# Layer-0 attention in another order on TensorE, ACT and DVE, with the last batch's softplus chain in two halves

## The edit

TensorE: from batch 1 on the x projection (`project_x`) comes behind the four energies and not ahead of them, and the first input projection of the next batch ahead of dt 0 and 1. ACT: silu (`gated`) of a batch moves from the end of the batch before to behind the copy of q, and the copy of xd behind the exponentials; in the last batch the chain exp, ln, exp, square runs for pieces 0 and 1 and then for 2 and 3. DVE: the four softplus pieces of a batch move into the next one (before and after the copy of k, and behind the scaling of the probabilities); one convolution moves into the layer norm's wait for rstd, the two last ones behind the first two residuals; in the last batch two softplus pieces come ahead of the residuals.

```diff
--- before.py
+++ after.py
@@ -371,7 +371,7 @@
         jobs = [f"in0_{c}" for c in range(DC)]
         for b in range(NB):
             ins = [f"in{b + 1}_{c}" for c in range(DC)] if b + 1 < NB else [None] * DC
-            jobs += [f"xd{b}", f"dt{b}_0", f"dt{b}_1", ins[0], f"dt{b}_2", ins[1], f"dt{b}_3", ins[2], ins[3]]
+            jobs += [f"xd{b}", ins[0], f"dt{b}_0", f"dt{b}_1", f"dt{b}_2", ins[1], f"dt{b}_3", ins[2], ins[3]]
         jobs = [(j, "act") for j in jobs if j]
         side = Ring(sem, "l3p", (6, 7), jobs + [(f"spare{k}", None) for k in range(len(jobs) % 2)])
         in_proj_in, conv_in = early["in_proj_in"], early["conv_in"]
@@ -460,13 +460,16 @@
                 for job, w in (("q", wq), ("k", wk)):
                     ring.wait_for(pe, b, free=job)
                     ring.fill(product(pe, bank(job), [(w[:, c, :], ctx_t[b][:, c, :]) for c in range(CC)]))
-                project_x(b)
+                if b == 0:
+                    project_x(b)
                 for m in range(ST):
                     ring.wait_for(pe, b, free=f"e{m}", drained=["q", "k"])
                     ring.fill(product(pe, bank(f"e{m}"), [(qt[:, m * P:(m + 1) * P], kt[:])]))
+                if b > 0:
+                    project_x(b)
+                project_in(b + 1, 0)
                 project_dt(b, 0)
                 project_dt(b, 1)
-                project_in(b + 1, 0)
                 project_dt(b, 2)
                 pe.wait_ge(probs_ready, (b + 1) * ST)
                 for n in range(ST):
@@ -520,25 +523,25 @@
                 act.activation(magnitude[:, b % 2, c, :], bank(job, side), ACT.Abs, bias=dt_b[:, c:c + 1]).then_inc(sign_split, 1)
                 side.drain(act.activation(relu[:, b % 2, c, :], bank(job, side), ACT.Relu, bias=dt_b[:, c:c + 1]), job)
 
-            def small_exp(b):
-                for c in range(DC):
+            def small_exp(b, pieces):
+                for c in pieces:
                     if b > 0:
                         act.wait_ge(dt_ready, (b - 1) * DC + c + 1)
                     act.wait_ge(sign_split, b * DC + c + 1)
                     act.activation(small[:, c, :], magnitude[:, b % 2, c, :], ACT.Exp, scale=-1.0).then_inc(exp_done, 1)
 
-            def logarithm(b):
-                for c in range(DC):
+            def logarithm(b, pieces):
+                for c in pieces:
                     act.wait_ge(exp_done, b * DC + c + 1)
                     act.activation(magnitude[:, b % 2, c, :], small[:, c, :], ACT.Ln, bias=two[:, 0:1]).then_inc(ln_done, 1)
 
-            def inverse(b):
-                for c in range(DC):
+            def inverse(b, pieces):
+                for c in pieces:
                     act.wait_ge(ln_done, b * DC + c + 1)
                     act.activation(ratio[:, c, :], magnitude[:, b % 2, c, :], ACT.Exp, scale=-1.0).then_inc(ratio_exp, 1)
 
-            def squares(b):
-                for c in range(DC):
+            def squares(b, pieces):
+                for c in pieces:
                     act.wait_ge(ratio_done, b * DC + c + 1)
                     act.activation(magnitude[:, b % 2, c, :], ratio[:, c, :], ACT.Square).then_inc(squared, 1)
 
@@ -552,27 +555,38 @@
                 xt_drain(act, "act", g, ring, b, xt)
                 ring.wait_filled(act, b, "q")
                 ring.drain(act.activation(qt[:], bank("q"), ACT.Identity, bias=bias[:, 0:1]), "q")
-                take_xd(b)
+                if b > 0:
+                    gated(b)
+                if b == 0:
+                    take_xd(b)
                 for m in range(ST):
                     act.wait_ge(max_ready, b * ST + m + 1)
                     ring.drain(act.activation(probs[:, m, :], bank(f"e{m}"), ACT.Exp, bias=neg_max[:, m:m + 1],
                                               accum_out=total[:, m:m + 1]), f"e{m}")
+                if b > 0:
+                    take_xd(b)
+                pad(b + 1, 0)
                 signs(b, 0)
                 signs(b, 1)
-                pad(b + 1, 0)
                 signs(b, 2)
                 for n in (0, 2):
                     ring.wait_filled(act, b, f"pt{n}")
                     copy(act, "act", ring, f"pt{n}", probs_t[:, n, :], bank(f"pt{n}"))
                 pad(b + 1, 1)
                 signs(b, 3)
-                small_exp(b)
-                pad(b + 1, 2)
-                logarithm(b)
-                pad(b + 1, 3)
-                inverse(b)
-                squares(b)
-                gated(b + 1)
+                if b < NB - 1:
+                    small_exp(b, range(DC))
+                    pad(b + 1, 2)
+                    logarithm(b, range(DC))
+                    pad(b + 1, 3)
+                    inverse(b, range(DC))
+                    squares(b, range(DC))
+                else:
+                    for pieces in ((0, 1), (2, 3)):
+                        small_exp(b, pieces)
+                        logarithm(b, pieces)
+                        inverse(b, pieces)
+                        squares(b, pieces)
 
         @blk.vector
         def _(dve):
@@ -620,8 +634,12 @@
                 convolve(0, c)
             for b in range(NB):
                 xt_drain(dve, "dve", g, ring, b, xt)
+                if b > 0:
+                    softplus(b - 1, 0)
                 ring.wait_filled(dve, b, "k")
                 ring.drain(dve.tensor_scalar(kt[:], bank("k"), bias[:, 1:2], None, ALU.add), "k")
+                if b > 0:
+                    softplus(b - 1, 1)
                 for m in range(ST):
                     ring.wait_filled(dve, b, f"e{m}")
                     dve.tensor_reduce(neg_max[:, m:m + 1], bank(f"e{m}"), AX.X, ALU.max,
@@ -635,27 +653,35 @@
                     dve.wait_ge(inv_ready, b * ST + m + 1)
                     dve.tensor_scalar(probs[:, m, :], probs[:, m, :], inv[:, m:m + 1], None,
                                       ALU.mult).then_inc(probs_ready, 1)
-                convolve(b + 1, 0)
+                if b > 0:
+                    softplus(b - 1, 2)
+                    softplus(b - 1, 3)
+                else:
+                    convolve(b + 1, 0)
                 for n in (1, 3):
                     ring.wait_filled(dve, b, f"pt{n}")
                     copy(dve, "dve", ring, f"pt{n}", probs_t[:, n, :], bank(f"pt{n}"))
                 if b > 0:
-                    softplus(b - 1, 2)
-                    softplus(b - 1, 3)
+                    convolve(b + 1, 0)
                 if b == NB - 1:
                     ring.wait_for(dve, 0, drained=[f"out{ST - 1}"])
                 if b == 0:
                     dve.wait_ge(early["x_in"], 16)
-                ln.vector(dve, b, (b + 1) % NB, lambda: ring.wait_filled(dve, b, "xt3"))
-                convolve(b + 1, 1)
-                convolve(b + 1, 2)
+
+                def xn_free(b=b):
+                    convolve(b + 1, 1)
+                    ring.wait_filled(dve, b, "xt3")
+
+                ln.vector(dve, b, (b + 1) % NB, xn_free)
+                if b == NB - 1:
+                    softplus(b, 0)
+                    softplus(b, 1)
                 residual(dve, ring, b, "out0", g, b * ST, g["gate"][:, 0:1])
                 residual(dve, ring, b, "out1", g, b * ST + 1, g["gate"][:, 0:1])
+                convolve(b + 1, 2)
                 convolve(b + 1, 3)
                 residual(dve, ring, b, "out2", g, b * ST + 2, g["gate"][:, 0:1])
                 residual(dve, ring, b, "out3", g, b * ST + 3, g["gate"][:, 0:1])
-                softplus(b, 0)
-                softplus(b, 1)
             softplus(NB - 1, 2)
             softplus(NB - 1, 3)
             conv_st.end()
```

## What the kernel has to compute

```python
# L0 attention: x_m added to x, gated
query = jnp.einsum('bnc,dc->bnd', teacher_features, Wq) + bq
key = jnp.einsum('bnc,dc->bnd', teacher_features, Wk) + bk
energy = jnp.einsum('bnd,bmd->bnm', query, key)
attention = jax.nn.softmax(energy, axis=-1)
x_m = jnp.einsum('bln,bmn->blm', teacher_logits, attention)
...
# L3: of the context alone
x = jnp.einsum('bld,ed->bel', hidden_states, in_proj_w)
xc = conv(x, conv_w)                      # 4 taps, depthwise
x = silu(xc + conv_b[None, :, None])
x_dbl = jnp.einsum('bdl,ed->bel', x, x_proj_w)
dt_low, Bm, Cm = jnp.split(x_dbl, [dt_rank, dt_rank + d_state], axis=1)
dt = jnp.einsum('brl,dr->bdl', dt_low, dt_proj_w)
dt = jax.nn.softplus(dt + dt_proj_b[None, :, None])
```

## The kernel as it stood

| | before |
|---|---|
| median of 3 runs | 3520.1 us (3517.28 to 3525.03) |
| the profiled execution | 3514.03 us, span 3512.3 us |
| mean granted TensorE clock | 0.957 |
| busy over the whole span: PE, DVE, ACT, POOL | 89%, 74%, 52%, 40% |
| xt transposes begin, batches 1, 2, 3 | 68.72, 112.80, 164.84 us |
| wait of TensorE for residuals ahead of batch 3 (xt, q) | 4.28 and 2.10 us |
| product of two pairs (q, k, input projection), usual | 1.88 us |
| last three operations of a convolution on DVE, usual | 2.33 us |
| one softplus piece on DVE (five operations) | 3.5 us |
| last output product ends | 208.2 us |
| last DVE operation of the stage ends | 226.1 us |
| first work of `l0_ffn` | 231.1 us |

### One profiled run, no edit

How to read it: one execution, slowest core, us unless ns; L and a number is a source line. 1 busy time by engine, 2 the same in 40 slices (tenths; PEclk the granted TensorE clock), 3 DMA queues, 4 the chain that set the end, 5 groups by cost and what they waited for, 6 DMA issues and landing times. The chain is left out here.

```text
span 3512.3 us, 42714 instructions
## 1 busy us (share of the span) xinstructions
PE 3126.2 (89%) x14213; PEld 1828.2 (52%) x14244; DVE 2596.9 (74%) x3478; ACT 1831.7 (52%) x3430; POOL 1416.7 (40%) x957
## 2 busy tenths in 40 slices
PE   7869798999996888799999999999999788998985
PEld 3337554333333555455555555555555366786663
DVE  7865688877765888478777877787778764766886
ACT  5644343666663556465666566656555342664220
POOL 1122278000000000176777677767767544224430
PEclk9879899999998999899999999999999898999997
DMA  3037745222217200254555454445454356675321
GB/s 133 40 124 274 270 113 139 61 59 62 57 30 167 44 1 1 98 175 156 173 175 169 158 173 160 159 159 181 158 171 137 95 196 214 242 258 192 144 72 60
DMA packets 229749, 478.66 MB, mean 136 GB/s; under 512 B 36239, under 2 KB 69647, under 8 KB 213664
## 3 DMA queue, kind: packets, MB, share of 16 engines
q1 hardware_dynamic: 223296, 459.19, 40.6%
q0 software_dynamic: 6240, 16.81, 1.3%
HBM read 387.51 MB, written 92.06 MB: 137 GB/s over the span
## 5 line engine op out<-in xcount | busy, mean ns | idle before, releaser
L2387 POOL TENSOR_TENSOR l2x_inflow<-l2x_dtu,l2x_rows_b 128x512 f32<-128x512 f32 x256 | 420.1, 1641 | 269.3 <-DVE l2x_state L2276 262.7
L178 POOL TENSOR_TENSOR ln_work<-ln_work,minus_half 128x4 f32<-128x4 f32 (+1 forms) x34 | 33.2, 978 | 1016.1 <-DVE ln_work L166 1016.0
L2276 DVE TENSOR_TENSOR_SCAN l2x_state<-l2x_decay,l2x_inflow 128x512 f32<-128x512 f32 x256 | 384.0, 1500 | 17.0 <-ACT l2x_decay L2150 17.0
L1324 DVE TENSOR_REDUCE l1x_mx<-psum 128x2 f32<-128x1024 f32 x256 | 308.2, 1218 | 97.0 <-PE psum L1166 95.4
L2403 POOL TENSOR_TENSOR l2x_y_sum<-l2x_y_sum,l2x_state 128x512 f32<-128x512 f32 x224 | 354.8, 1584 | 33.0 <-DVE l2x_state L2285 33.0
L2085 ACT ACTIVATE l2x_probs<-psum,l2x_soft,l2x_norms 128x512 f32<-128x512 f32 x256 | 195.7, 775 | 319.1 <-DVE l2x_soft L2215 319.1
L1281 ACT ACTIVATE l1x_split<-psum 128x1024 f32<-128x1024 f32 x256 | 262.1, 1025 | 155.7 <-PE psum L1166 155.7
L2285 DVE TENSOR_TENSOR l2x_state<-l2x_state,l2x_rows_c 128x512 f32<-128x512 f32 x256 | 265.7, 1038 | 6.5
L126 PE MATMUL psum<-l2x_probs_t,l2x_v_tok 128*128 128x512 f32 x512 | 237.3, 607 | 29.1 <-ACT l2x_probs_t L212 26.0
L126 PE MATMUL psum<-l2x_xt,l2x_wq 128*128 128x512 f32 x512 | 231.0, 595 | 7.8 <-issue 6.2
L126 PE MATMUL psum<-l2x_kt,l2x_qt 128*128 128x512 f32 x512 | 230.5, 593 | 4.0 <-ACT l2x_probs L2085 4.0
(11 more groups left out here) (459 smaller groups left out, 7202.3 us busy)
## 6 DMA issues: line engine op xcount, KB each, us to landing
l2x_rows_b<-l3x_xd_dram SPq DMA_DIRECT2D x256, 256.0 KB, 3.5
l2x_rows_c<-l3x_xd_dram SPq DMA_DIRECT2D x256, 256.0 KB, 3.6
l2w_raw<-l_w SPq DMA_DIRECT2D x38, 1024.0 KB, 6.2
l2x_wkv<-l2x_kv_dram SPq DMA_DIRECT2D x32, 1024.0 KB, 6.9
l2w_raw<-l_w SPq DMA_DIRECT2D x38, 512.0 KB, 4.6
l1x_heads_dram<-l1x_stage SPq DMA_DIRECT2D x32, 512.0 KB, 3.3
l2x_wq<-l_wq SPq DMA_DIRECT2D x16, 1024.0 KB, 7.0
l2x_wo<-l_wo SPq DMA_DIRECT2D x16, 1024.0 KB, 5.3
```

Source lines behind the costliest of these rows:

```text
L1324: main.drain(dve.tensor_reduce(mx[:, gg % 2, :, j, t], g["psum"][:, b:b + 2, :], AX.X, ALU.max), f"m{n}_0", banks=2)
L2276: dve.tensor_tensor_scan(state[:, s % KEPT, :], decay[:, s % 3, :], inflow[:, s % 3, :], 0.0, ALU.mult, ALU.add).then_inc(scan_done, 1)
L2387: pool.tensor_tensor(inflow[:, s % 3, :], dtu[:], rows_b[:, s % 3, :], ALU.mult).then_inc(inflow_ready, 1)
```

## Forecast, written ahead of the run

The prediction took VectorE's work of 43 to 46 us per batch in layer-0 attention as the new bound. Gains of 7.5 us in the second period and 12.5 in the last batch sum to 20 us: 3500 us, range 3493 to 3509.

## On the chip

Change in run time: -0.49%.

| | before | after |
|---|---|---|
| median | 3520.1 us (3514.78 to 3537.24, 7 runs) | 3501.95 us (3498.29 to 3510.68, 7 runs) |
| ratio after to before | | 0.9951, 95% interval 0.9933 to 0.9969 |
| the profiled execution | 3514.03 us, span 3512.3 us | 3510.68 us, span 3509.0 us |
| mean granted TensorE clock | 0.957 | 0.957 |
| batch starts (xt transposes of batches 1, 2, 3) | 68.72, 112.80, 164.84 us | 72.57, 116.87, 161.24 us |

The account below looks back on a forecast made before the run.

Parts of the forecast that it names:

- VectorE work per batch, 43 to 46 us, is the new bound: Layer-0 attention, each batch: VectorE's counted work of 43 to 46 us would set the batch period, about 44.5 us.
- the second period falls by 7.5 us to about 44.5, the first stays: Layer-0 attention, spacing of batch starts: 7.5 us gained in the second period (52.0 us before), nothing in the first (44.1).
- The key copy behind one softplus piece: Layer-0 attention, VectorE: the key copy, standing behind a moved softplus piece, would cost TensorE 1 to 3 us.
- The last batch takes 48 to 49 us, a gain of 12.5: Layer-0 attention, last batch: 61.2 us would become 48 to 49, with shorter tail, boundary waits and slow products gone.
- The division: Last batch's gain: 8 of the 16 us softplus tail leave through the halves; boundary waits of 4.28 and 2.10 us go.
- The residuals are late because two convolutions stand ahead of them: Layer-0 batch boundary: VectorE's two convolutions delay the residuals that free TensorE's banks, causing waits of 3.88 and 2.10 us.
- 20 us, unchanged by later stages: Whole kernel: layer-0 attention's gain of 7.5 + 12.5 = 20 us, 0.57%, would reach the end undiminished.
- The strongest way to slower: Layer-0 attention: key copy and late x projection stall TensorE 5 us per batch, ACT's second half-chain ends later; 3530 us; slower 0.02.

## Looking back

### Why the prediction was right, and in which steps it was not

The prediction said 3500 us in a range of 3493 to 3509; the kernel takes 3501.95 us, 18 us less than before.

The main cause is where VectorE does the softplus pieces. Before, two of four stood ahead of a batch's layer norm, and two between the last residual and the next batch's key copy. Then VectorE was idle for 8.7 of 52.0 us in a batch: 3.9 us for ACT's copy of the next input projection, 2.4 us for the four energies, 1.2 us for rstd and small gaps. After that it was late with the residuals, for which TensorE waited 3.9 to 4.3 and 2.1 us. The change puts the pieces, and one convolution, into those waits. VectorE's idle time falls to 2.8 of 44.3 us in one profile and 1.4 of 44.7 in a second of the same kernel. TensorE's waits at the boundary fall from 6.0 and 6.4 us to 1.08 each in the one and to 2.75 and 4.15 us in the other. The kernel with all of the change except these moves (one convolution went back with them) took 3542.04 us, 40 us more; without any other single part, the convolutions' places, the order of TensorE and ACT, or the halved chain of the last batch, it stayed within 3 us of the changed kernel's median. Alone the moves were not timed, so it is shown that the gain needs them and not that they are enough. With the x projection ahead of the energies, as before, the late key would cost less, so the 40 us are the price of the new TensorE order without the softplus moves and not the gain of the moves.

Step by step:

- Predicted: VectorE work per batch, 43 to 46 us, is the new bound; the second period falls by 7.5 us to about 44.5, the first stays. Measured: 52.04 to 44.37 us, a gain of 7.67, and 44.08 to 44.30, with VectorE busy for 41.5 and TensorE for 42.7 of the 44.3 us. In the second profile the periods were 41.00 and 44.68 us, with VectorE busy for 39.8 and 43.3 and TensorE for 39.4 and 41.4. So both engines are near full, and which one is the fuller goes with TensorE's granted clock (0.92 in the first profile; 1.00 and 0.96 in the second). That VectorE alone is the bound did not come true in the first profile, and its busy time was 39.8 to 43.3 us where 43 to 46 had been counted. Old order against new, the two periods together took 96.1 us (95.4 in the kernel with nothing but the last batch changed) and take 88.7 or 85.7.
- Predicted: The key copy behind one softplus piece costs TensorE 1 to 3 us. Measured 1.08 us, and 0.85 to 2.31 us in the second profile.
- Predicted: The last batch takes 48 to 49 us, a gain of 12.5. Measured 48.86 and 12.39 in one profile, 53.96 and 7.29 in the other, so the close match is in part luck. The division did not hold either: the prediction let 8 us leave the tail behind TensorE's last output through the halves by themselves. That tail fell from 17.9 us to 11.9 and 10.7, and the rest is TensorE's last output, which came 6.4 us earlier after the transposes in the one profile and 0.1 us in the other. Put alone on the old order, the halves and the two early pieces made the kernel no faster (ratio 1.0003, 0.9986 to 1.002): there VectorE comes to the residuals when TensorE's outputs are all but done (207.4 and 208.2 us in the kernel before) and waits for none of them, so an early half has no wait to fill. With the new order but without the halves VectorE waits 8.3 us for outputs and the stage ends 5.5 to 6.3 us later, while the median was 3500.75 us. The halves pay only where VectorE would wait for the outputs. This term was right in sum, in one profile, and wrong in cause.
- Predicted: The residuals are late because two convolutions stand ahead of them. This step failed. With both put back ahead of the first residuals the kernel took 3501.72 us, TensorE's transposes waited for nothing and q for 0.23 us. The two convolutions were in the way only because VectorE was already late by the softplus pieces ahead of them; once it is not, their place costs nothing that the time shows. The first batch of the kernel before shows the same: two convolutions stand ahead of its first residuals as well, but no softplus pieces, and the sixteen transposes behind it, at 68.72 us, run without a wait.
- Predicted: 20 us, unchanged by later stages. The trace pair shows 16.0 us in the stage, since the first batch lost 3.85 us to a lower granted clock (0.79 over 25 to 41 us, where the profile before had 1.00). From batch 1 on the gain is 19.9 us, and 17.7 in a second profile of the same kernel. The medians differ by 18. The spans of single executions hide this: two profiles of the same changed kernel are 4.9 us apart. The slower one lost 9.8 us of its lead in and around the routing stage, 6.0 of them where VectorE ran beside GpSimd's splits (four operations took 8.32 us in place of 1.9, a small one 4.46 in place of 0.16). The other lost 9 us between 600 and 640 us to a granted clock of 0.51 over 604 to 632 us, where it was 0.98 before.
- The strongest way to slower, a stall of 5 us per batch for the key and the x projection, did not come. It came only in the kernel with the softplus pieces put back, as 3.18 to 5.58 us for the key and 4.18 us for the residuals.

On that meeting of VectorE and GpSimd the Trainium skill, page "GPSIMD Engine Reference", section "Specifications", says that GpSimd's SBUF interfaces are shared with VectorE, with contention for VectorE instructions in a two-port mode or with two SBUF inputs. The trace shows the contention, 1.92 us alone and 8.32 us beside the splits; which of the two conditions held, no run here shows.

Left open: what the halves are worth in the whole time. The stage shows 3.8 to 6.3 us, the medians 0 with intervals of half a per cent. Open too is what the softplus moves gain on the old order of TensorE and ACT.

### What to carry to other kernels

When an engine that is not busy all the time delays another at a boundary, count its idle time over the whole period and look for work that is free to move into it, before looking at what stands just ahead of the late operation. A chain cut into halves only helps if the engine that ends the stage has a wait that the early half can fill: look there first, and not at the wait inside the chain. For a gain of half a per cent compare stage by stage and by medians, never by two spans, and profile a kernel twice before a wait of 2 us is called gone.

### What the runs showed of the hardware

TensorE's granted clock in the first batch differed from run to run with the same work ahead of it. Over 25 to 41 us it was 1.00 in the profile before, and 0.79 and 0.89 in two profiles of the changed kernel, where the x projection, after the same wait of 3.18 us, took 6.46 and 5.30 us, in part at the lower of the clock's two levels (1.2 and 2.4 GHz); it took 3.60 us before. The Trainium skill, page "TensorE: Matmul & The Clock Gate", section "What's actually happening", calls the gate's window free-running and the count of slow matmuls run-variable. The trace agrees: the same program shows 0.79 and 0.89.

A small operation can be held for microseconds beside GpSimd: three of VectorE's 128x4 operations, in three profiles, took 2.80, 2.86 and 4.46 us while GpSimd worked on a 128x2048 product, and 0.17 us or less where it did not.

A switch of ACT's function table cost 1.3 us: the halved chain has an exponential until 186.31, a load of 1.28 us from 186.33 and the logarithm at 187.62 us.
